# A transformer block on one core: five stores on ScalarE's queue and the rows of ones sent first, ahead of the first unit

**Trace summary.** One profiled execution on the slowest core, in us unless ns is written; L12 is line 12 of the kernel. 1 busy time (PEld: TensorE's weight loads), 2 busy tenths in 40 slices (PEclk: granted clock), 3 DMA queues, 4 the chain that ended last, 5 costly groups with the idle time before them and its releaser, 6 DMA issues. The chain is left out here.

```text
span 1577.6 us, 26522 instructions
## 1 busy us (share of the span) xinstructions
PE 1498.1 (95%) x9036; PEld 730.0 (46%) x9036; DVE 1123.5 (71%) x3069; ACT 911.0 (58%) x1754; POOL 548.3 (35%) x1012
## 2 busy tenths in 40 slices
PE   8899999999999999999999999999999967999997
PEld 4443443445344444444454445344443433676674
DVE  6878887877787788778887887787883166455451
ACT  2177777677767777677777777767767401112111
POOL 4122333442444235233433442343213211443442
PEclk9599999999999999999999999999999988999999
DMA  6776661955286547746572856185500120444443
GB/s 135 157 134 106 128 93 69 127 109 107 92 117 117 98 103 122 125 93 105 119 120 88 113 119 110 70 116 114 85 3 3 41 85 14 124 92 120 117 97 51
DMA packets 82490, 155.46 MB, mean 99 GB/s; under 512 B 13012, under 2 KB 46420, under 8 KB 82356
## 3 DMA queue, kind: packets, MB, share of 16 engines
q1 hardware_dynamic: 76212, 145.25, 47.6%
q0 software_dynamic: 6144, 8.52, 3.2%
HBM read 96.52 MB, written 53.08 MB: 95 GB/s over the span
## 5 line engine op out<-in xcount | busy, mean ns | idle before, releaser
L829 ACT ACTIVATE probs<-bank_ps 128x512 f32<-128x512 f32 (+1 forms) x1408 | 730.3, 579 | 243.7 <-PE bank_ps L613 235.0
L920 DVE TENSOR_REDUCE chunk_max<-bank_ps 128x1 f32<-128x512 f32 x1024 | 653.6, 683 | 139.8 <-PE bank_ps L652 135.9
L652 PE MATMUL bank_ps<-k_stack,q_stack 62*128 62x512 f32 (+3 forms) x1536 | 533.5, 430 | 7.4 <-DVE chunk_max L920 4.1
L613 PE MATMUL bank_ps<-q_stack,k_stack 64*128 64x512 f32 (+3 forms) x1536 | 510.7, 421 | 25.5 <-ACT probs L829 22.6
L652 PEld LDWEIGHTS bank_ps<-k_stack,q_stack 62*128 62x128 f32 x1536 | 246.7, 190 | 370.7 <-DVE chunk_max L920 200.6
L923 DVE CUSTOM_DVE_ANT_0 masked<-bank_ps,causal 128x128 bf16<-128x128 f32 (+3 forms) x512 | 232.9, 485 | 62.2 <-PE bank_ps L652 58.7
L631 PE MATMUL out_ps<-probs,v_cross 128*32 128x512 f32 x2048 | 275.1, 609 | 0.0
L613 PEld LDWEIGHTS bank_ps<-q_stack,k_stack 64*128 64x128 f32 x1536 | 233.3, 188 | 82.6 <-ACT probs L829 76.2
L1093 POOL TENSOR_TENSOR pool_idle<-pool_idle 128x1 f32<-128x1 f32 x292 | 56.8, 194 | 579.4 <-ACT probs L829 383.9
L1418 ACT ACTIVATE h<-h_ps,b1T 128x512 f32<-128x512 f32 x64 | 44.0, 687 | 240.4 <-PE h_ps L1354 125.4
L1369 PE MATMUL o_ps<-w2T,h 128*128 128x256 f32 x512 | 114.6, 380 | 3.3 <-DVE o L1520 3.1
(11 more groups left out here) (165 smaller groups left out, 1365.7 us busy)
## 6 DMA issues: line engine op xcount, KB each, us to landing
parts_dram<-parts SPq DMA_DIRECT2D x70, 512.0 KB, 2.7
k_stack<-parts_dram SPq DMA_DIRECT2D x180, 192.0 KB, 11.5
q_stack<-parts_dram SPq DMA_DIRECT2D x180, 128.0 KB, 10.6
w1T<-in_L_ffn_fc1s SPq DMA_DIRECT2D x8, 1024.0 KB, 5.0
w2T<-in_L_ffn_fc2s SPq DMA_DIRECT2D x8, 1024.0 KB, 7.4
z_rows<-z_sb SPq DMA_DIRECT2D x8, 528.0 KB, 3.1
x_sb<-in_x SPq DMA_DIRECT2D x8, 512.0 KB, 3.8
ctxT<-in_ctx SPq DMA_DIRECT2D x8, 512.0 KB, 4.8
```

What stands on the lines that cost most here:

```text
L613: mm = pe.matmul(bank_of(turn)[:, of.at:of.end], k_stack[base:base + SIDE, g, pair, of.keys:of.keys + P], q_stack[base:base + SIDE, g, pai ...
L652: return pe.matmul(bank[:, 0:n], q_stack[base:base + MAX_ROWS, g, pair, qc:qc + P], k_stack[base:base + MAX_ROWS, g, pair, k0:k0 + n], sta ...
L829: nc.scalar.activation(probs[:, buffer(u, i, p), side, columns], bank_of(("score", g, i, p, side))[:, columns], ACT.Exp, scale=SCALE)\
L920: nc.vector.tensor_reduce(dst, bank[:, 0:n], AX.X, ALU.max).then_inc(max_done, 1)
```

**Starting point.**

| | before |
|---|---|
| median of the timed runs | 1584.2 us |
| profiled execution, its own time / its span | 1579.36 us / 1577.6 us |
| PE / DVE / ACT / POOL busy, share of the span | 95% / 71% / 58% / 35% |
| mean granted TensorE clock | 0.973 |
| granted clock in 40 to 50, 50 to 60, 60 to 70 us | 0.50, 0.50, 0.50 |
| SyncE's queue issues the five stores of the second half | 48.48 to 53.31 us |
| DMA moved, 50 to 60 us | 273 GB/s |

**Computes.**

```python
q, k, v = heads(ln(x) @ Wq + bq), heads(ln(x) @ Wk + bk), heads(ln(x) @ Wv + bv)
y = softmax(causal(q @ k.T * scale)) @ v
qc, kc, vc = heads(ln(x) @ Wcq + bcq), heads(ctx @ Wck + bck), heads(ctx @ Wcv + bcv)
y = y + softmax(qc @ kc.T * scale) @ vc
x = x + y @ Wp + bp
# then: scores = ln(x) @ gate_w.T; each of 8 experts takes its top 512 rows;
# layernorm, fc1, gelu, fc2, weighted, added back
```

**Change tried.** The two transfers of the rows of ones go from behind the stores to ahead of all fills of the stacks in SyncE's queue. The five stores of the second half leave that queue: ScalarE begins them, after its last high part and ahead of its first copy of a "v" piece.

```diff
@@ SyncE, prologue
             sp.wait_ge(q_clear, 2)
             sp.wait_ge(k_clear, 2)
+            sp.wait_ge(ones_set, 1)
+            for side in range(SIDES):
+                rows = k_stack[SIDE * side + MAX_ROWS:SIDE * side + SIDE].rearrange("p s h n -> p (s h n)").bitcast(F32)
+                sp.dma_start(rows.rearrange("p (c n) -> p c n", n=T),
+                             ones_row[0:SHIFT_ROWS].unsqueeze(1).broadcast_to(
+                                 [SHIFT_ROWS, UNITS * UH // SIDES * K_COLS // T, T])).then_inc(ones_in, 16)
             sp.wait_ge(*freed(prologue_piece(PROLOGUE.index(("qc", 0)))))
             fill_directly(0, 0, True, first_in[0])
...
-            for name in HALF_PIECES:
-                store_parts(prologue_piece(PROLOGUE.index((name, 1))))
-            sp.wait_ge(ones_set, 1)
-            for side in range(SIDES):
-                (the same two transfers)
             put_shift(0, 0)
@@ ScalarE
+            def store_parts(piece):
+
+                a, e = COL[piece.name]
+                act.wait_ge(*halves_ready(piece))
+                act.dma_start(parts_dram[piece.half, :, :, a:e].rearrange("t c n -> c t n"), parts_of(piece).bitcast(F32))\
+                    .then_inc(parts_out, 16)
+
             for n in range(len(PROLOGUE)):
                 if n == UNWEIGHTED:
                     act.wait_ge(weights_in, LOADS)
                 elif n == ALONE:
+                    for name in HALF_PIECES:
+                        store_parts(prologue_piece(PROLOGUE.index((name, 1))))
                     act.wait_ge(v_bias_done, 1)
                     act.wait_ge(consts, 3)
                 piece(prologue_piece(n), prologue_bank(n))
```

**Outcome.** The kernel now needs 0.72% more time.

| | before | after |
|---|---|---|
| median of the timed runs | 1584.2 us (1579.7 to 1585.86) | 1594.33 us (1590.97 to 1596.77) |
| ratio, 95% interval | | 1.0072 [1.0050, 1.0095] |
| profiled execution / span | 1579.36 / 1577.6 us | 1596.77 / 1594.9 us |
| first maximum (first product of TensorE on the stacks) | 27.3 us | 39.6 us |
| first scores of the first unit | 67.7 us | 81.9 us |

What follows compares the result with a forecast made beforehand. The prediction took the prologue, from the first maximum on, as bound by VectorE's chain of maxima, begun when the first pair's fill lands. It summed +2.0 + 1.0 - 0.2 = +2.8 us, to 1587.0 us, between 1582.0 and 1591.0.

Steps and rivals of the forecast that it cites:

- The ones' 2.04 us of issuing: In the prologue, ones issued ahead of the fills push the first pair's fill, first maximum and all 68 maxima back 2.0 us.
- The stores were to cost this fill 0 to 2 us, 1 in the middle: Five stores begun by ScalarE at about 26 us share DMA engines with this fill's last transfers: 0 to 2 us more.
- What is taken away lies off the path: SyncE's queue, free about 7 us earlier, gains little: its next item, the shift, waits for the 48th maximum, also moved back.
- the 0.2 us that were forecast as gain: Before the first scores, at most 0.2 us hung on the shift's landing; its shorter way through DRAM counts as -0.2 us.
- ScalarE is idle while it would issue: In the prologue, beginning the stores from ScalarE's queue falls in its idle time; no term for it in the sum.
- A later start is a later end: Behind the first scores TensorE is busy 95% of the span, so a delayed start delays the end.
- the way by which the change was to gain: First unit: earlier shift and fills reduce contention, half clock ends sooner, 1581 us; faster by over 0.3% given 0.06.
- The sum: Whole kernel: +2.0 (ones) + 1.0 (stores) - 0.2 (shift) = +2.8 us, from 1584.2 to 1587.0 us.

**Why the prediction was wrong.**

Forecast were 1587.0 us, within 0.3% of before, between 1582 and 1591 us. Measured were 1594.33 us, 0.7% slower. The main cause: the two transfers of the rows of ones, 192 KB at 25 to 27 GB/s, occupy the DMA path for 7 to 8 us at the moment when the first pair's fill should run, and the fill, so delayed, then runs into the five stores. The first maximum moved from 27.3 to 39.6 us.

- The ones' 2.04 us of issuing were to push the first pair's fill back by 2.0 us: this is the step that failed. It priced the transfers by their issue and not by their drain. With the ones moved ahead alone, the first maximum came at 34.5 us, 7.2 us late, and the kernel took 1589.36 us, 1.0030 [1.0012, 1.0048] times the kernel before. With a quarter of their bytes ahead, and the stores moved, it came at 30.5 us, 3.2 us late, about half of that from the ones. The trace of before held the price: at 59 to 64 us only 0.12 to 0.13 of the DMA engines' time was busy, with 25 to 27 GB/s, and from the small shift store at 57.21 us to the next transfer, which waits for it, 7.2 us went by.
- The stores were to cost this fill 0 to 2 us, 1 in the middle: mis-sized, because it was taken for a fill in its old place. With the stores moved alone this term is 0 (first maximum at 27.4 us, the kernel at 0.9973 [0.9947, 1.0000] times before). With both moved it is 39.6 - 34.5 = 5.1 us, as the delayed fill shares the DMA engines with 2.6 MB of stores begun at 25.54 us: 2.0 us of it in the q fill, whose issues take 11.34 us and not 9.35, and 3.1 us in the k fill, which is issued from 30.36 us on and takes 6.87 us and not 3.75. The two halves of the change do not add up. At the first maximum 7.2 us and 0 make 12.3; in the medians the ones alone cost 5.5 us, the stores alone cost nothing, and both together cost 10.1.
- A term was missing: the clock. TensorE, without a product from 25.5 us on, fell from the full clock (2.4 GHz) to the half (1.2 GHz) between 30 and 31 us, while it had kept the full clock to 39.6 us before. The first v piece (16 products of the projection for v) took 3.78 us instead of 2.05. The full clock came back at about 44 us, so only the first products paid: from the first maximum to the first scores the changed kernel took 42.3 us instead of 40.4, and this term is 1.9 us. Where the half clock stayed it cost more: the run with a quarter of the ones ahead had it to 88 us and took 45.1 us for that stretch, and the run with the ones alone moved, with no store in its way, had it to 91 us and took 45.2. With added products that kept TensorE busy until the first maximum, the full clock lasted to 49 us and the stretch took 40.2 us. Each is one execution, and why the full clock came back at 44 us in some and not in others is not shown.
- "What is taken away lies off the path": right. The shift's way through DRAM, from its store to the next transfer, shrank from 7.2 us to 1.5 (71.61 to 73.12 us), but it landed well ahead of the first scores at 81.89 us, which began together with the last maximum product, and that had waited for VectorE. Before, they had begun 0.2 us behind it, so the 0.2 us that were forecast as gain are there.
- "ScalarE is idle while it would issue": right for the stores. Its next copy, of a v piece, waited for TensorE's product anyway.
- "A later start is a later end": right. First to last scores took 1176.3 and 1176.7 us. So the way by which the change was to gain, less contention in the first unit and an earlier end of the half clock, gave nothing: the last stretch at half clock ended at 92 us and not at 77.
- The sum, by what was measured at the first scores: +7.2 (ones), +5.1 (ones and stores together), +1.9 (clock) = +14.2 us, where +2.8 had been forecast. The two profiles are single executions; the medians differ by 10.1 us, and the interval of the ratio spans 8 to 15 us.

**What to carry to other kernels.**

A transfer's place in a queue is priced by the time its bytes need to drain, not by its issue: ask how many partitions it reads and writes, and look for a stretch of the trace in which it runs alone. One or two partitions moved 25 to 27 GB/s here, and such a transfer belongs where nothing waits behind it, in any queue. Two moves which are cheap one by one can cost together, when the first delays the victim into the second.

**What the runs showed of the hardware that was not expected.**

- Spread over more DMA engines the ones kept them 0.82 busy and still moved 27 GB/s; on two engines, 0.13 busy, they moved the same. A high busy share of the DMA engines did not mean a high rate.
- A transfer that drains slowly is seen in the issues of those behind it. With only the ones beside them, six issues took 9.35 us where six had taken 3.78, and 6.38 us when the ones had been begun from another engine's queue.
- TensorE, 97% busy from 40 to 50 us before the change and from 55 to 65 us after it, stayed at the half clock all that time.
- The full clock came back at about 44 us in the changed kernel, just behind the first v piece. In the run with the ones alone moved, the same v piece also ran at the half clock and took the same 3.78 us, and the half clock stayed to 91 us.
